# New issue orders on every engine of a four-layer graph network

## What was changed

The order of the operations in the lists of SyncE, GpSimd, ScalarE, VectorE and TensorE is changed. A lag that falls by one, together with a place at the end of the list in place of the start, leaves the operation nearly where it was in time. `ss` moves from the end of a step on TensorE to a place behind `v` of the next step. On SyncE the loads of `x`, `A0`, `A1` and `A3` and the store have smaller lags, `degree_row` goes out with lag 1 and `degree_spread` one SyncE step after it, with lag 2; both had lag 3. The second `if k == 0` in VectorE's list is merged with the one before it. No operation is added or removed.

```diff
--- before.py
+++ after.py
@@ -318,15 +318,15 @@
                 if 0 < k - lag < B:
                     op(k - lag)
 
-            for k in range(B + 7):
+            for k in range(B + 6):
                 reload(k, load_xT, 0)
-                reload(k, load_A1, 3)
-                reload(k, load_A0, 2)
-                reload(k, load_x, 1)
-                turn(k, store, 7)
-                reload(k, load_A3, 4)
-                turn(k, degree_row, 3)
-                turn(k, degree_spread, 3)
+                reload(k, load_A3, 3)
+                reload(k, load_x, 0)
+                reload(k, load_A0, 0)
+                reload(k, load_A1, 1)
+                turn(k, store, 6)
+                turn(k, degree_spread, 2)
+                turn(k, degree_row, 1)
             for q in range(2):
                 sp.wait_ge(stored[q], 16 * (B // 2))
 
@@ -422,24 +422,24 @@
 
             def tick(run, k):
                 run(xT_lo, 0)
-                run(rs4, 5)
-                run(aT_lo, 4)
-                run(w1_lo, 2)
-                run(rs0, 1)
-                run(r_lo, 3)
                 run(rs1, 2)
                 run(rs2, 3)
                 run(x2_lo, 2)
                 run(yf_lo, 3)
                 run(xb, 0)
+                run(T, 1)
                 run(u_lo, 2)
-                run(T, 1)
                 run(rs3, 3)
                 run(pT, 0)
                 run(T_lo, 1)
                 run(pT_lo, 0)
-
-            walk(B, tick, 6)
+                run(aT_lo, 3)
+                run(w1_lo, 1)
+                run(rs0, 0)
+                run(r_lo, 2)
+                run(rs4, 4)
+
+            walk(B, tick, 5)
 
         @block.scalar
         def _(act):
@@ -610,33 +610,33 @@
             def tick(run, k):
                 run(xT_hi, 0)
                 run(x3T_hi, 4)
+                run(r, 3)
                 run(HTb_step, 1)
-                run(r, 3)
                 run(w1_hi_step, 2)
                 run(sq, 3)
                 run(r_hi, 3)
+                run(ya_sb, 4)
                 run(G_hi_step, 1)
-                run(outp, 5)
                 run(x1, 1)
                 if k == 1:
                     layer3_high()
+                run(yb_hi, 4)
                 run(x1T_hi, 1)
-                run(ya_sb, 4)
-                run(yb_hi, 4)
                 run(x2, 2)
-                run(x2_hi, 2)
                 if k == 0:
                     act.wait_ge(p_done, 4)
                 run(v_hi_step, 0)
+                run(x2_hi, 2)
+                run(zs, 1)
                 run(yf_hi, 3)
-                run(zs, 1)
                 run(y2_hi, 1)
                 run(t_hi, 0)
                 if k == 0:
                     layer1_high()
+                run(e1, 1)
                 run(u_hi, 2)
-                run(e1, 1)
                 run(aT_hi, 3)
+                run(outp, 5)
                 run(eT, 0)
                 if k == 0:
                     layer2_high()
@@ -973,8 +973,8 @@
                 run(v_lo_step, 0)
                 run(HT_step, 0)
                 run(lk, 1)
+                run(y2_lo, 1)
                 run(u, 2)
-                run(y2_lo, 1)
                 run(t_lo, 0)
                 if k == 0:
                     layer1_operands()
@@ -990,7 +990,6 @@
                 run(w1, 1)
                 if k == 0:
                     layer1_folded()
-                if k == 0:
                     layer2_operands()
                 run(z0, 0)
                 run(stats0, 0)
@@ -1001,13 +1000,13 @@
                     layer3_weights()
                 run(sqs, 2)
                 run(h1, 1)
+                run(G_lo_step, 0)
                 run(dinv, 0)
-                run(G_lo_step, 0)
                 run(stats1, 1)
-                run(x2b, 2)
                 run(x1T_lo, 0)
+                run(yb_lo, 3)
                 run(hstat, 2)
-                run(yb_lo, 3)
+                run(x2b, 1)
                 run(scol, 0)
                 run(yf, 2)
 
@@ -1253,6 +1252,7 @@
                 if k == 0:
                     pe.wait_ge(p_done, 1)
                 run(v, 0)
+                run(ss, 3)
                 if k == 1:
                     pe.wait_ge(p_done, 5)
                 run(y2, 1)
@@ -1282,7 +1282,6 @@
                 run(gram, 0)
                 run(y, 2)
                 run(x1T, 0)
-                run(ss, 2)
 
             walk(B, tick, 5)
```

## The computation

```python
x = layernorm(x + L0(x, adj)); x = layernorm(x + L1(x, adj))
x = layernorm(x + L2(x, adj)); x = layernorm(x + L3(x, adj))
# L0: w = adj * exp(q @ k.T); (w / w.sum(-1)) @ v, with q, k, v linear in x
# L1: alpha = A * exp(leaky_relu(si + sj)); T = alpha / alpha.sum(-1)
#     relu(x @ Wk[0] + T @ x @ Wk[1] + T @ T @ x @ Wk[2] + biases)
# L2: H = adj != 0; conv(x, W) = D^-1 H B^-1 H^T (x @ W.T) + b, D = H @ adj[0]
#     conv(layernorm(relu(conv(x, W1))) * gamma + beta, W2) + x
# L3: agg = adj @ x / adj.sum(-1); relu(concat(x, agg) @ W.T)
```

## Where the time went without the edit

| what | before |
|---|---|
| time, median of 3 (lowest to highest) | 987.65 us (987.07 to 987.73) |
| profiled execution: its time, its span | 987.52 us, 985.7 us |
| mean granted TensorE clock, share of full speed | 0.98 |
| busy: PE, VectorE, ScalarE, GpSimd | 95%, 80%, 70%, 69% |
| chain of waits that ended last | PE 91%, VectorE 4%, ScalarE 2%, GpSimd 1%, DMA 0% |
| transfer of a degree row out; spread back (issue to landing) | 7.8 us; 4.4 us |

### One profiled run, no edit

The page is one execution under the profiler, slowest core; times in us unless marked ns, Lnnn a source line. Parts: engine busy times, 40 slices in busy tenths (PEclk is TensorE's granted clock), DMA queues, the critical chain, the costliest instruction groups (busy, mean ns, idle before and its releaser), DMA issues.

```text
span 985.7 us, 20377 instructions
## 1 busy us (share of the span) xinstructions
PE 932.9 (95%) x6904; PEld 888.6 (90%) x6904; DVE 788.2 (80%) x2967; ACT 688.0 (70%) x1415; POOL 676.6 (69%) x713
## 2 busy tenths in 40 slices
PE   6678999999999999999999999999999999999973
PEld 5568999999999999999999999999999999999862
DVE  3656788888888888888888888888888888888753
ACT  2256678777777777777777777777777777777631
POOL 1245787777777877777778777777787777777641
PEclk9799999999999999999999999999999999999995
DMA  8111121222232112222222212223212123111100
GB/s 250 34 49 60 60 49 48 51 71 70 66 70 69 51 46 53 71 71 65 71 69 51 61 38 71 67 69 71 71 49 66 33 71 90 36 49 38 29 11 22
DMA packets 72408, 59.95 MB, mean 61 GB/s; under 512 B 15600, under 2 KB 71920, under 8 KB 72304
## 3 DMA queue, kind: packets, MB, share of 16 engines
q1 hardware_dynamic: 72304, 58.65, 22.1%
HBM read 50.21 MB, written 8.42 MB: 59 GB/s over the span
## 4 chain that ended last, share of the span: by engine, by line
PE 91%; DVE 4%; ACT 2%; POOL 1%; issue 1%; DMA 0%; SPq 0%; ACTq 0%; POOLq 0%; DVEq 0%
PE ps L1032 45%; PE ps L1039 23%; PE ps L1021 14%; PE ps L1130 3%; PE ps L1123 1%; PE ps L1118 1%; PE ps L1045 1%; PE ps L1217 1%; POOL RL L345 1%; PE ps L1157 1%; DMA cols<-in_bkey 0%; ACT X L452 0%; DVE sm L748 0%; DVE wk_lo L714 0%; DVE Y L763 0%
## 5 line engine op out<-in xcount | busy, mean ns | idle before, releaser
L349 POOL TENSOR_TENSOR sm<-sm,minus_half 128x2 f32<-128x2 f32 x128 | 100.5, 785 | 113.6 <-DVE sm L759 112.1
L1032 PE MATMUL ps<-Y,RB 128*128 128x258 f32 x768 | 111.3, 288 | 7.9 <-DVE Y L763 4.6
L452 ACT ACTIVATE X<-Z,sm 128x256 f32<-128x256 f32 x192 | 104.7, 597 | 17.0 <-DVE Z L965 10.5
L1032 PEld LDWEIGHTS ps<-Y,RB 128*128 128x128 f32 x768 | 98.8, 191 | 9.1 <-DVE Y L763 5.2
L748 DVE BATCH_NORM_STATS2 sm<-Z 128x6 f32<-128x256 f32 x256 | 95.8, 416 | 2.3
L345 POOL TENSOR_TENSOR RB<-E,RB 128x512 fp32r<-128x512 f32 x64 | 83.0, 1297 | 6.4 <-ACT RB L447 6.1
L1021 PE MATMUL ps<-wk_hi,RA 128*128 128x512 f32 x256 | 85.6, 396 | 0.2 <-DVE Y L763 0.2
L345 POOL TENSOR_TENSOR RL<-R,RH 128x1024 fp32r<-128x1024 f32 x32 | 76.7, 2396 | 3.0 <-ACT RH L447 3.0
L447 ACT ACTIVATE Y<-ps 128x512 fp32r<-128x512 f32 x96 | 57.5, 599 | 26.2 <-DVE K L858 24.5
L1032 PE MATMUL ps<-RA,RB 128*128 128x256 f32 x512 | 71.6, 282 | 4.3 <-ACT RB L480 3.1
L345 POOL TENSOR_TENSOR RB<-U,RB 128x512 fp32r<-128x512 f32 x32 | 41.6, 1299 | 48.9 <-ACT RB L447 48.9
(11 more groups left out here) (193 smaller groups left out, 3233.7 us busy)
## 6 DMA issues: line engine op xcount, KB each, us to landing
A<-in_adjT SPq DMA_DIRECT2D x96, 256.0 KB, 3.3
xT<-in_xT SPq DMA_DIRECT2D x32, 256.0 KB, 2.7
x<-in_x SPq DMA_DIRECT2D x32, 256.0 KB, 3.0
out_x<-O SPq DMA_DIRECT2D x32, 256.0 KB, 2.2
w_bc<-deg_rows SPq DMA_DIRECT2D x32, 128.0 KB, 4.4
st_w<-in_W2T SPq DMA_DIRECT2D x1, 512.0 KB, 5.9
st_w<-in_W1T SPq DMA_DIRECT2D x1, 512.0 KB, 5.9
deg_rows<-sm SPq DMA_DIRECT2D x32, 1.0 KB, 7.8
```

What stands on the lines that cost most here:

```text
L349: pool.tensor_tensor(rstd(l, g), veps(l, g), minus_half[:, :], ALU.pow).then_inc(s["rs" + l], 1)
L452: last = act.activation(dst[:, t, :], src[:, t, :], ACT.Identity, bias=nbias(l, g)[:, t:t + 1], scale=rstd(l, g)[:, t:t + 1])
L1032: pe.matmul(out, lhs(i, k, a), rhs(i, k, b), start=(i % per_bank == 0 and k == 0 and m == 0), stop=False)
```

## Expected

The prediction took the matrix engine to bound the kernel wherever its pipeline is full, with no gain there. Filling and draining gain 0 to 2 us: 987.65 - 0.9 gives about 986.8 us, range 983 to 990.5 us.

## On the chip

The kernel now needs 0.79% more time.

The kernel after takes 995.14 us (993.74 to 996.16) beside 987.36 us for the kernel before on the same chip: a ratio of 1.0079, with a 95% interval of 1.0061 to 1.0097. The change makes the kernel slower by 7.8 us, and the forecast range is missed. The profiled executions have spans of 992.4 us after and 985.7 us before.

A forecast was written before the change was run, and what follows sets the result against it.

The forecast's parts named there:

- TensorE bounds the full step: Full pipeline: the matrix engine, busy 932.9 of 985.7 us, sets the step, which cannot get shorter by more than noise.
- The statistics start about 0.7 us later: Row-statistics product moves behind the next step's value product; VectorE, which began on the statistics at 517.56, begins 0.7 us later.
- The power on GpSimd ends as much later as the statistics start: GpSimd's power moves from 519.25 to about 519.95; the scaling started at 519.98, so the delay is just hidden.
- The margin it gave as 0.2 us: Row scaling ended at 520.85, against a TensorE product that starts at 521.03: 0.2 us to spare.
- The strongest way to be slower: Scaling ends 0.2 us beyond the margin in some 29 full steps: 5.8 us, hence 993.4 us; chance of slower 0.23.
- The degrees' second transfer: It waits a step longer, but still has most of a step before it is read; no cost given.
- Filling and draining: First and last slices, holding 52.8 us of TensorE idle time: order within one graph nearly kept, gain 0 to 2 us.

## Review

### Why the prediction was wrong

The forecast was no change, 986.8 us in a range of 983 to 990.5 us; the kernel after takes 995.14 us, 0.79% more than before (0.61% to 0.97%).

The main cause is one wait of 0.25 us in every full step. A full step is the time from one start of the second half of the Gram product on TensorE to the next, with the pipeline full. TensorE's first product of layer 2 needs a PSUM bank that VectorE's row scaling has to be done with; the scaling needs row statistics that GpSimd turns into a factor, with a power as its last operation. In the new lists that factor is ready 0.97 us later in the step than before. Measured from the second half of the Gram product, the power on GpSimd ended at 6.96 us before and ends at 7.93 us after; VectorE's scaling started at 7.68 us and starts at 7.97 us; the product started at 8.73 us and starts at 8.99 us. The full step grew from 28.11 to 28.36 us, which over 28 steps is 6.9 us. Two separate parts make up the 0.97 us, and only together do they pass the 0.72 us that the power had in hand:

- 0.60 us: the statistics start later (5.27 to 5.87 us in the step). The new lists do this twice over: the sums-of-squares product `ss` stands behind the next step's value product and ends 5.80 us into the step, and VectorE's low half of `yb` stands ahead of the statistics. With the product alone put back the step stayed at 28.35 us; the product's new place alone was not run. With the product put back and the low half of `yb` taken out of the way as well, it was 28.11 us, and the kernel took 987.32 us (ratio to before 1.0005, 0.9989 to 1.0021).
- 0.38 us: GpSimd's first, tiny operation on the statistics takes 0.58 us instead of 0.20, because VectorE's doubled residual `x2b`, which reads two SBUF tensors, now runs beside it. With that VectorE operation alone put back the operation took 0.20 us, the step 28.13 us, and the kernel 989.36 us (1.0027, 1.0010 to 1.0044). The Trainium skill, in "SBUF — State Buffer", section "Who interferes with whom", says that a VectorE instruction with two SBUF inputs contends with a GpSimd instruction that reads SBUF. The trace agrees: all 30 overlapped operations were long (median 0.58 us), the two others 0.20 us; before, 31 of them ran beside a VectorE operation that reads one tensor from PSUM and one from SBUF, and took 0.20 us.

Point by point:

- *TensorE bounds the full step, so it cannot get shorter, only longer by a wait.* Right: no kernel had a full step under 28.11 us.
- *The statistics start about 0.7 us later, because the sums-of-squares product moves behind the value product.* The size was nearly right (0.60 us). The reason was half of it: the low half of `yb`, moved ahead in VectorE's list, gives the same delay by itself, as the run with the product put back showed.
- *The power on GpSimd ends as much later as the statistics start, at about 519.95 us against a scaling at 519.98 us, so the delay is just hidden.* This step failed. It carried the operations of GpSimd over at their old durations; the chain grew by 0.97 us, not 0.7, since one of them was stretched by 0.38 us. The forecast did not name the move of the doubled residual at all. The margin it gave as 0.2 us was the one between the scaling's end and the product's start, and it was hardly there: 0.15 us lie between the two also in the kernel after, where the product waits for the scaling. What the power had in hand was the 0.72 us ahead of the scaling.
- *The strongest way to be slower: the scaling is 0.2 us too late in each of some 29 steps, 5.8 us.* That is what happened, at 0.25 us in 28 steps. It was given a chance of 0.23 because the sum above left it out by hundredths of a microsecond; a sum that ends 0.03 us from the edge says little on which side the time will be.
- *The degrees' second transfer, one step later, still has most of a step before it is read.* Right as far as that transfer goes: it was issued at 447.46 us of the profiled run, 13.8 us behind its row (about 8 us before), and its reader ran at 471.60 us. But two early steps in which ScalarE starts late, while five loads of 256 KB are under way, add about 2.6 us (29.90 and 29.46 beside 28.36 us). With SyncE's old list put back alone those two went. At these two places every kernel with SyncE's new list had long steps (29.00 to 30.03 us), and none of the four with its old list had. ScalarE waited there for a product of TensorE that was announced 1.8 and 1.3 us after its modelled end; why it was late was not settled. In the time the two steps do not show: with SyncE's list put back alone the kernel still took 993.28 us, 0.72% more than before.
- *Filling and draining: 0 to 2 us of gain.* Not shown either way. In the profiled runs the second half of the first Gram product came at 34.0 us instead of 36.2, but in six kernels with parts of the change it came at 34.1 to 36.3 us, without order by their lists.

The spans of the profiled runs add up: 6.9 us from the waits, about 2.6 us from the two long steps, 0.2 us from smaller differences, 2.3 us less ahead of the first Gram product and 0.7 us less behind the last one give 6.7 us, which is 992.4 less 985.7.

### What to carry to other kernels

When a list is reordered around an engine that never stops, add up the slack of each chain that feeds it, with all moves in the sum, and with each operation's duration beside its new neighbours: here two delays of 0.60 and 0.38 us cost at most 0.02 us each when alone, and together 0.25 us in every step. An engine that counts as 100% busy can still wait, since modelled ends of matmuls cover short waits; compare starts of the same instruction from step to step. And look at what GpSimd does at the place to which a VectorE operation on two SBUF tensors is moved.

### What the runs showed of the hardware

- A VectorE operation of 0.68 us on two SBUF tensors, started first, lengthened whichever small GpSimd operation ran beside it: from 0.20 to 0.58 us, from 0.70 to 1.07 us, and in one kernel from 0.69 to 1.16 us (medians). In each case this is 0.14 or 0.15 us less than what VectorE's operation still had to run when GpSimd's started (0.52, 0.52 and 0.62 us). VectorE's own operation stayed at 0.68 to 0.69 us.
- In two early steps ScalarE stood still for 2.4 and 2.0 us, until a product of TensorE was announced 1.8 and 1.3 us after its modelled end, with five loads under way (in the first at 31 GB/s) and, in the first alone, a transfer of instructions of 1.8 us just ahead of the restart. In later steps the same five loads went out close together and the full step stayed at 28.36 us. The Trainium skill, in "Runtime: NRT & Kernel Launch", section "Instruction fetch mechanics", says that each sequencer fetches its instructions through a DMA queue of its own; the profile lists such transfers as a separate kind, on two queues, so it does not show one queue for each engine. That TensorE waited for its instructions is a guess here, and 21 transfers of 2.3 to 3.6 us in the kernel before went with no long step.
